# A graph-attention and mixture-of-experts kernel: finer signals in the first shared split, later counts, entries and gathers, late transposes copied by VectorE

**Trace summary.** The page is one execution under the profiler, slowest core; times in us unless marked ns, Lnnn a source line. Parts: engine busy times, 40 slices in busy tenths (PEclk is TensorE's granted clock), DMA queues, the critical chain, the costliest instruction groups (busy, mean ns, idle before and its releaser), DMA issues.

```text
span 1283.6 us, 25955 instructions
## 1 busy us (share of the span) xinstructions
PE 1217.3 (95%) x7721; PEld 1092.5 (85%) x7722; DVE 787.4 (61%) x1678; ACT 576.5 (45%) x1310; POOL 661.9 (52%) x789
## 2 busy tenths in 40 slices
PE   4989999999999988999799989999999999999996
PEld 1978898798888888999698979999999899999886
DVE  5888699878977766403978415443544544544652
ACT  2466677567666654434233333332333333333431
POOL 3665467446454546145354544554554545555663
PEclk9989999999999975799899989999999999999999
DMA  7313122211221130601011136654555755565643
GB/s 195 102 42 105 33 68 84 67 35 42 68 67 42 45 119 7 237 9 25 11 24 17 35 77 177 149 138 80 108 131 131 210 142 139 147 147 139 143 82 67
DMA packets 50110, 118.35 MB, mean 92 GB/s; under 512 B 10736, under 2 KB 11248, under 8 KB 50032
## 3 DMA queue, kind: packets, MB, share of 16 engines
q0 software_dynamic: 18832, 43.26, 18.2%
q1 hardware_dynamic: 31200, 74.10, 17.6%
HBM read 85.23 MB, written 32.11 MB: 91 GB/s over the span
## 4 chain that ended last, share of the span: by engine, by line
PE 65%; DMA 11%; DVE 9%; issue 7%; POOL 4%; ACT 2%; DVEq 1%; POOLq 0%; SPq 0%; ACTq 0%
PE o_ps L1347 15%; DMA out_rows<-t_sb,sidx 10%; PE tr_ps L1332 8%; PE o_ps L1520 5%; PE o_ps L1521 5%; PE o_ps L1522 5%; PE f_ps L1403 4%; PE f_ps L1535 4%; PE f_ps L1537 3%; PE f_ps L1536 3%; PE f_ps L1545 2%; DVE attention L979 1%; PE tr_ps L1507 1%; PE tr_ps L1520 1%; PE tr_ps L1521 1%
## 5 line engine op out<-in xcount | busy, mean ns | idle before, releaser
L468 POOL TENSOR_SCALAR attention<-attention,mx 128x512 f32<-128x512 f32 x256 | 187.9, 737 | 175.0 <-DVE mx L979 172.8
L1520 PE MATMUL o_ps<-split,xT_hi 128*128 (+1 forms) x720 | 242.2, 336 | 3.1 <-DVE xT_lo L1258 3.1
L1521 PE MATMUL o_ps<-split,xT_hi 128*128 (+1 forms) x720 | 234.3, 325 | 0.0
L1522 PE MATMUL o_ps<-split,xT_lo 128*128 (+1 forms) x720 | 233.2, 324 | 0.0
L669 ACT ACTIVATE attention<-tr_ps 128x512 f32<-128x512 f32 x256 | 152.8, 602 | 157.8 <-PE tr_ps L1332 156.2
L606 POOL DMA_INDIRECT out_rows<-t_sb,sidx x72 | 126.4, 1755 | 166.1 <-DVE t_sb L1272 95.9
L968 DVE SCALAR_TENSOR_TENSOR f_ps<-f_ps,scol,t_sb 128x512 f32<-128x512 f32 x256 | 181.0, 753 | 20.1 <-ACT f_ps L662 13.6
L1332 PE MATMUL tr_ps<-ident,attention 128*128 128x128 f32 x1024 | 170.2, 293 | 17.9 <-POOL attention L468 16.8
L1347 PEld LDWEIGHTS o_ps<-attention 128*128 128x128 f32 x1024 | 141.7, 209 | 28.1 <-issue 26.3
L1347 PEld LDWEIGHTS o_ps<-feat_even,attention 128*128 128x128 f32 x1024 | 135.9, 204 | 18.8 <-issue 17.8
L1254 DVE TENSOR_TENSOR hid<-sg,o_ps 128x352 f32<-128x352 f32 x73 | 37.9, 519 | 185.4 <-ACT sg L805 184.6
(11 more groups left out here) (237 smaller groups left out, 2149.6 us busy)
## 6 DMA issues: line engine op xcount, KB each, us to landing
w_stage<-in_experts SPq DMA_DIRECT2D x36, 704.0 KB, 5.7
t_sb<-t_rows SPq DMA_DIRECT2D x64, 256.0 KB, 3.2
w_stage<-in_experts SPq DMA_DIRECT2D x18, 768.0 KB, 7.2
x_sb<-in_x SPq DMA_DIRECT2D x4, 1024.0 KB, 7.0
out_rows<-x_sb SPq DMA_DIRECT2D x4, 1024.0 KB, 5.6
xn_rows<-x_sb SPq DMA_DIRECT2D x4, 1024.0 KB, 4.7
out_rows<-t_sb POOLq DMA_DIRECT2D x16, 256.0 KB, 4.0
out_rows<-t_sb,sidx POOLq DMA_INDIRECT x72, 4.8
```

Of the source, the lines that this page charges most:

```text
L468: nc.gpsimd.tensor_scalar(ring[:, r % RING, :], ring[:, r % RING, :], -1.0, mx[:, r % RING:r % RING + 1], ALU.mult, ALU.add).then_inc(shif ...
L1520: nc.tensor.matmul(bank, xT_hi[:, i, k, :], hi, start=(k == 0), stop=False)
L1521: nc.tensor.matmul(bank, xT_hi[:, i, k, :], lo, start=False, stop=False)
L1522: last = nc.tensor.matmul(bank, xT_lo[:, i, k, :], hi, start=False, stop=(k == KC - 1))
```

**Starting point.**

| | us |
|---|---|
| median of 3 runs (lowest to highest) | 1277.47 (1272.87 to 1278.17) |
| the profiled execution's own time, and its span | 1285.38, 1283.6 |
| TensorE busy in the span | 1217.3 (95%) |
| VectorE, ScalarE, GpSimd busy | 787.4, 576.5, 661.9 |
| VectorE in each attention step: slope (L968) and score (L979), mean of one | 0.753 and 0.683 |
| first shared `up` ends, late turns of graph 2 begin | at 519.4 |
| second shared `up` begins | at 531.2 |

**Reference program.**

```python
h = gat_layer(ctx, layernorm(x), W0, ...)      # softmax(leaky_relu(s_i + t_j) + mask) @ feat + b, then elu
x = x + gat_layer(h, layernorm(x), W1, ...)
t = layernorm(x)
scores = softmax(t @ gate_w.T)                 # 16 experts; best 2 of 4 groups, then best 4
out = sum_e cw[:, e] * (swiglu(t @ up[e].T) @ down[e].T)
return x + out + swiglu(t @ shared_up.T) @ shared_down.T
```

**Patch.** The high part of the first shared unit's split signals every block of 512 columns (`first_high`) instead of every piece of three blocks, and ScalarE starts it at step 4 of the last unit instead of 8; GpSimd still starts at 12. The first two high parts of tokens move from steps 28 and 29 to 22 and 24. The first piece of the second unit's split moves ahead of the end of ScalarE's loop. The late turns of graph 2 are copied by VectorE, alternately from two banks, with VectorE's last elu step and the low parts of the second split around them. Graph 3's late turns, the counts and the entries come one step later, the exponential of the router one step earlier. GpSimd's four gathers, all ahead of shared step 28 before, come behind steps 28, 28, 29 and 30.

```diff
-        LATE_AT, SOFTMAX_AT, COUNTS_AT, ENTERS_AT = 2, 9, 13, 18
+        LATE_AT, SOFTMAX_AT, COUNTS_AT, ENTERS_AT = 3, 8, 14, 19
+        GATHER_AT = (28, 28, 29, 30)
-        SPLIT_HIGH_AT, SPLIT_LOW_AT = 8, 12
+        SPLIT_HIGH_AT, SPLIT_LOW_AT = 4, 12
+        SHARED_X_AT = (22, 24)
 # GpSimd, first_split_low
-                pool.wait_ge(hi_ready, p + 1)
+                pool.wait_ge(first_high, n + 1)
 # GpSimd, shared steps
-            for s in range(SS - 4):
+            for s in range(SS):
                 shared_step(s)
-            for g in range(G):
-                pool.wait_ge(xn_out[g], 16)
-            pool.wait_ge(pads_out, 64)
-            pool.wait_ge(tables_ready, 1)
-            for b in range(GATHERS):
-                gather(b, b, b + 1, -1)
-            for s in range(SS - 4, SS):
-                shared_step(s)
+                if s == GATHER_AT[0]:
+                    for g in range(G):
+                        pool.wait_ge(xn_out[g], 16)
+                    pool.wait_ge(pads_out, 64)
+                    pool.wait_ge(tables_ready, 1)
+                for b in range(GATHERS):
+                    if s == GATHER_AT[b]:
+                        gather(b, b, b + 1, -1)
 # ScalarE, first_split
-                high = nc.scalar.activation(split[:, a:b], w_stage[:, a:b], ACT.Copy)
-                if b == PIECES[p][1]:
-                    high.then_inc(hi_ready, 1)
+                nc.scalar.activation(split[:, a:b], w_stage[:, a:b], ACT.Copy).then_inc(first_high, 1)
 # ScalarE, attention loop
-                if r in (TILES - 4, TILES - 3):
-                    shared_x(r - TILES + 4, r - TILES + 4)
+                if r - R * (NU - 1) in SHARED_X_AT:
+                    n = SHARED_X_AT.index(r - R * (NU - 1))
+                    shared_x(n, n)
+                if r == TILES + NC - 1:
+                    second_split(0)
 # ScalarE, behind the loop
-            second_split(0)
             act.wait_ge(x2_ready, G * HP - 1)
             shared_silu(0)
-            for n in range(NC):
-                copy_late(n)
-                if n < 2:
-                    second_split(n + 1)
+            second_split(1)
+            second_split(2)
             shared_silu(1)
 # VectorE
-                if r % 8 == 2 and 0 <= (r - 18) // 8 < TILES // 8:
+                if r % 8 == 2 and 0 <= (r - 18) // 8 < TILES // 8 - 1:
                     elu_step((r - 18) // 8)
...
+            second_low(0)
+            for n in range(NC):
+                if n == 2:
+                    elu_step(TILES // 8 - 1)
+                dve.wait_ge(late_turned, n + 1)
+                if n == 0:
+                    dve.wait_ge(xn_out[LATE[0]], 16)
+                nc.vector.tensor_copy(tile_T(LATE[0] * NC + n), f_ps[:, n % 2, :].rearrange("p (k q) -> p k q", k=KC)).then_inc(late_copied, 1)
+            second_low(1)
+            second_low(2)
 # TensorE, late_turn
-                if n >= 1:
-                    pe.wait_ge(late_copied, n)
+                bank = n % 2 if n < NC else 1
+                if n >= 2:
+                    pe.wait_ge(late_copied, n - 1 if n < NC else n)
                 for k in range(KC):
-                    last = nc.tensor.transpose(f_ps[:, 1, k * P:(k + 1) * P], x_sb[:, t, k * P:(k + 1) * P], ident[:])
+                    last = nc.tensor.transpose(f_ps[:, bank, k * P:(k + 1) * P], x_sb[:, t, k * P:(k + 1) * P], ident[:])
```

More of the change, by code:

```diff
@@ L302, in gat_then_experts @@
         xn_out = [sem(f"xn_out{g}") for g in range(G)]
+        first_high = sem("first_high")
         late_turned = sem("late_turned")
@@ L723, in first_split, with second_split @@
                 act.wait_ge(raw_in[p], 16)
-                high = nc.scalar.activation(split[:, a:b], w_stage[:, a:b], ACT.Copy)
-                if b == PIECES[p][1]:
-                    high.then_inc(hi_ready, 1)
+                nc.scalar.activation(split[:, a:b], w_stage[:, a:b], ACT.Copy).then_inc(first_high, 1)
+            def second_split(p):
+                a, b = PIECES[p]
+                if p == 0:
+                    act.wait_ge(mixed, TILES)
+                act.wait_ge(raw_in[p], 32)
+                nc.scalar.activation(split[:, 2 * WL + a:2 * WL + b], w_stage[:, WL + a:WL + b], ACT.Copy).then_inc(hi_ready, 1)
             def shared_x(t, i):
@@ L837, in copy_late @@
                 act.wait_ge(late_turned, n + 1)
-                act.wait_ge(xn_out[LATE[n // NC]], 16)
+                act.wait_ge(xn_out[LATE[1]], 16)
                 nc.scalar.activation(tile_T(LATE[0] * NC + n), f_ps[:, 1, :].rearrange("p (k q) -> p k q", k=KC), ACT.Copy).then_inc(late_copied, 1)
[L841 to L846, removed]
-            second_split(0)
             act.wait_ge(x2_ready, G * HP - 1)
             shared_silu(0)
-            for n in range(NC):
-                copy_late(n)
-                if n < 2:
-                    second_split(n + 1)
+            second_split(1)
+            second_split(2)
             shared_silu(1)
@@ L1101, in wide, with second_low @@
                 return ap.unsqueeze(len(ap.shape)).to_broadcast(list(ap.shape) + [n])
-            for p, (a, b) in enumerate(PIECES):
-                dve.wait_ge(hi_ready, PARTS + p + 1)
+            def second_low(p):
+                a, b = PIECES[p]
+                if p == 0:
+                    dve.wait_ge(lo_ready, PARTS)
+                dve.wait_ge(hi_ready, p + 1)
                 nc.vector.tensor_tensor(split[:, 3 * WL + a:3 * WL + b], w_stage[:, WL + a:WL + b],
                                         split[:, 2 * WL + a:2 * WL + b].bitcast(f32), ALU.subtract).then_inc(lo_ready, 1)
+            second_low(0)
[8 more added lines that the diff above has]
+            second_low(2)
             for c in range(NC):
@@ L1246, in split_low @@
                 a, b = PIECES[p]
-                dve.wait_ge(hi_ready, count_before + p + 1)
+                dve.wait_ge(hi_ready, count_before - PARTS + p + 1)
                 nc.vector.tensor_tensor(split[:, bass.ds((i * 2 + 1) * WL + a, b - a)], w_stage[:, bass.ds(i * WL + a, b - a)],
```

**Forecast.** The prediction saw TensorE stopping or running at half clock in four places between 460 and 770 us. Savings of 15, 5, 8 and 4 us, 32 of 1277.5, gave 1245 us, range 1231 to 1261.

**Outcome.** The kernel now needs 2.6% less time.

The changed kernel takes 1242.8 us (median; 1239.5 to 1250.5) against 1277.8 us before (1272.9 to 1278.8). The ratio is 0.974, 95% interval 0.969 to 0.980: 33 us by the ratio, 35.0 us by the medians. The profiled execution took 1245.9 us, with a span of 1244.2 us, and its mean granted TensorE clock rose from 0.963 to 0.980.

A forecast was written before the change was run, and what follows sets the result against it.

The forecast's parts named there:

- The step of 15 us for the last unit: Last attention unit: GpSimd no longer waits for ScalarE's split; 17 us less, taken as 15.
- VectorE's 1.58 us a step: Last attention unit: VectorE's work makes some 1.58 us for each of about 21 remaining steps, TensorE near 82% busy.
- 54 less 36: Last attention unit: 33 us of steps and 3 us of tail instead of 54, called 17 us less.
- The cause of the half clock: Last attention unit: after the first stop for GpSimd, transposes and mixes take 0.85 and 1.60 us, 2.45 a step.
- The handover, "some 5 us": Late turns and logits, 519.4 to 531.0 us: two banks and VectorE's copies save some 5 us, second split takes part back.
- Counts and entries, 8 us: Router: the 8.3 us wait for the ranks goes, entries may then wait 2 us; 8 us less with the clock's dip.
- The gathers, 4 us for spreading them over steps: TensorE's two waits of 2.9 us for hidT_lo: spreading the gathers removes the first and its dip, 4 us.
- The second wait of 2.9 us: The other half of hidT_lo's 5.8 us of waits; spreading the gathers was to remove only the first.
- The sum of 32 us: Last unit 15, handover 5, counts and entries 8, gathers 4: 32 us of 1277.5.

**Why the prediction was nearly right, and where it was not.**

**The main cause.** About half of the gain comes from the last attention unit. GpSimd, which feeds TensorE, no longer waits for ScalarE's high part of the shared weights: TensorE's waits for GpSimd fell from 7.5 to 1.0 us, and, with no such stops between, its half clock from 44.8 to 10.0 us; the stretch from the unit's gate logits to the first shared `up` shrank from 59.0 to 38.5 us. With the earlier start alone the old kernel took 1264.8 us instead of 1278.6 beside it, with the finer signal alone 1263.7; the changed kernel without these two took 1260.6. In the two profiles with the stops the stretch took 59.0 and 52.1 us, in the four without, the logits left where they were, 37.8 to 41.5. So a lead of four steps is what helps, by whichever of the two; the prediction named both together.

**The step of 15 us for the last unit** measured 20.5 us in the profiled pair and 16 us in timed runs of either part alone. Its bound was wrong: I reckoned that VectorE's 1.58 us a step would hold TensorE to 82% busy. TensorE was busy for 37.44 of 38.50 us, and in the one execution that kept the full clock the unit's last 23 steps took 32.7 us, 1.42 a step. The ring between VectorE and GpSimd holds five steps, and VectorE's lead in it, so I read it, lasts nearly to the end of the unit. From the end of the logits to the first shared `up` it took 31.4 us, not 36. (54 less 36 is 18, not the 17 us that I took off to 15.)

**The cause of the half clock** was half wrong. I put its start down to the first stop. The first fall, at 461.8 us before, comes in the same place in kernels without any stop, with TensorE busy without a gap: behind the first 16 of 32 small gate-logit matmuls, or among or behind the others. Spread over four steps instead of two they left it at full clock in the one execution measured, but so did the crowded logits of graph 0 there; what lowers the clock at this place stays open. The stops account for the rest: before, the clock had come back to full by 479 us, fell again at 482.3 us right behind the second stop, and at 496.0 us in the third. These two falls are 27 of the 44.8 us at half clock, and without the stops they are gone.

**The handover, "some 5 us",** is the step that failed, where two banks and VectorE's copies were to shorten the late turns and logits: it takes 19.4 us instead of 18.0. (The sum counted the 5 us whole, though the second split was to take a part back; and the half clock there starts at 523.3 us before, not at 519.4.) What the step left out is VectorE's normalization of graph 2, 9.1 us long, which stands ahead of the copies on VectorE. In the profile before, TensorE ran the last attention steps at half clock, and the normalization ended 1.8 us ahead of the first shared `up`. In all six other profiles TensorE runs these steps at full clock and the normalization ends 2.4 to 2.9 us behind that point, also where the split was put back. Behind it follow ScalarE's split, VectorE's low part and the first late copy; TensorE waits 3.4 us, and runs the logits and half of the next `up` at half clock again. The low parts of the second split, put behind the copies, are the last thing that `up` waits for. The two banks and VectorE's copies seem to be worth 1 to 2 us: with the split changed alone, so with the normalization as late but the old copies, the same stretch took 20.4 and 21.3 us.

**Counts and entries, 8 us,** measured 10.5 us in the profiled pair: the wait of 8.3 us for the ranks went, and with it the half clock behind it; the entries did not wait more (1.7 us against 2.2). With the router's old step numbers put back the wait was 8.3 us again, the ratio rose by 0.0075, 10 us, and the stretch around the counts by 10.0 us.

**The gathers, 4 us for spreading them over steps,** measured 3.5 us in the profiled pair: 4.6 where all four had stood together, and 1.1 given back one step later, where GpSimd, between two gathers, is 0.9 us late with the hidden tile. The second wait of 2.9 us, behind the last shared step, stayed as foreseen. No run put the gathers back alone, but the step where they had stood takes 10.7 to 11.0 us in the three profiles with the four together and 6.3 us in the four with them apart.

The sum of 32 us met 33 by the ratio and 35 by the medians. That it met so well is in part luck: the last unit was taken too low, the handover too high, and the two errors nearly cancelled.

**What to carry to other kernels.**

Where two engines walk the same loop and one hands work to the other, look at how many steps the giver is ahead: a signal for each block and an earlier start are two ways to the same lead, and either alone will do. A short wait on the busiest engine can cost more than its length when its clock falls behind it (here 6.5 us less of waits came with 20.5 us less of stretch), so price the stretch, not the wait. And when a stretch is shortened, ask which engine's work had ended just ahead of it: here VectorE's normalization, hidden before, became the next bound and ate what the handover should have gained.

**What the hardware showed that was not expected.**

TensorE's clock fell while TensorE was busy for 5.00 of 5.00 us: from 279 to 284 us of the changed kernel, behind the logits of graph 0, the mean clock is 0.56 with no gap in its work, and at the same kind of place in the last unit transposes and mixes go from 0.44 and 0.84 to 0.85 and 1.6 us. What ran just before were matmuls of 16 columns, 32 of them in the first place and the first 16 of 32 in the second. The Trainium skill, page "TensorE: Matmul & The Clock Gate", section "Part 1: The HAM clock gate (the "warmup" mystery)", ties the low level to an idle engine. Its two levels, 1.2 and 2.4 GHz, agree with the 0.85 against 0.44 us; an idle engine is not what the trace shows at this fall. That the same logits left the clock at 1.00 in another execution says that something else, not seen here, has a part in it.

The pace of the first 50 us is not that of the PEclk column: it reads 1.00 for 35 to 40 us in both profiles, with 26 matmuls in one and 49 in the other. The record of the clock starts only at 48.8 us in the profile before, and at 33.9 us in the one after. Where a stretch has no change of clock on record before it, the duration of one known matmul is the safer witness.
